# A fused audio tower (tokenizer, linear attention, mixture of experts): light TensorE steps between pieces of the token product, routing spread over more turns, and another order of the first loads

**Trace summary.** One profiled execution on the slowest core, in us unless ns is written; L12 is line 12 of the kernel. 1 busy time (PEld: TensorE's weight loads), 2 busy tenths in 40 slices (PEclk: granted clock), 3 DMA queues, 4 the chain that ended last, 5 costly groups with the idle time before them and its releaser, 6 DMA issues.

```text
span 817.3 us, 10687 instructions
## 1 busy us (share of the span) xinstructions
PE 670.6 (82%) x3508; PEld 335.0 (41%) x3508; DVE 273.8 (33%) x666; ACT 153.7 (19%) x310; POOL 139.8 (17%) x129
## 2 busy tenths in 40 slices
PE   2788898998989765899988978987988878978840
PEld 0234445455444442445534434434434434534410
DVE  4554786866857664211111111111110110200100
ACT  0013313223132223111111011111110110211110
POOL 1022012020120220213121121121221211211010
PEclk9889987978889887899999999999999999999995
DMA  8377360210003054599999999999999999999945
GB/s 293 82 252 251 97 245 24 60 58 26 24 24 108 14 186 156 177 302 298 322 312 317 347 326 322 372 318 337 353 317 336 325 312 362 319 317 331 300 97 103
DMA packets 61929, 186.41 MB, mean 228 GB/s; under 512 B 7083, under 2 KB 7211, under 8 KB 61267
## 3 DMA queue, kind: packets, MB, share of 16 engines
q1 hardware_dynamic: 51939, 162.00, 56.8%
q0 software_dynamic: 9968, 24.14, 13.8%
HBM read 169.20 MB, written 18.87 MB: 230 GB/s over the span
## 4 chain that ended last, share of the span: by engine, by line
DMA 52%; PE 28%; DVE 8%; issue 5%; ACT 3%; SPq 2%; POOL 0%; DVEq 0%; ACTq 0%; POOLq 0%
DMA ring<-in_w_down 19%; DMA ring<-in_w_gate 15%; DMA ring<-in_w_up 13%; PE bank L1191 9%; PE bank L1201 8%; PE bank L1404 3%; DMA work<-in_x 2%; DVE st_h L850 1%; PE bank L1308 1%; PE bank L1261 1%; PE bank L1186 1%; PE bank L1275 1%; DMA out<-work,list_out 1%; DVE hvar L954 1%; PE bank L1425 1%
## 5 line engine op out<-in xcount | busy, mean ns | idle before, releaser
L1404 PE MATMUL bank<-ring,work 128*64 128x352 f32 x992 | 160.0, 468 | 34.3 <-DMA ring<-in_w_up 24.9
L1404 PEld LDWEIGHTS bank<-ring,work 128*64 128x64 f32 x992 | 77.5, 138 | 122.0 <-issue 91.2
L1191 PE MATMUL bank<-wmem,work 128*120 128x512 f32 x256 | 112.4, 596 | 0.7 <-issue 0.7
L1425 PE MATMUL bank<-ring,work 128*64 128x512 f32 x372 | 91.6, 628 | 19.5 <-DMA ring<-in_w_down 13.0
L1146 DVE COPY work<-bank 128x256 f32<-128x256 f32 x32 | 13.6, 424 | 276.0 <-PE bank L1412 276.0
L585 POOL DMA_INDIRECT out<-work,list_out x32 | 50.9, 1592 | 302.4 <-ACT work L771 192.7
L1201 PE MATMUL bank<-wmem,work 128*120 128x512 f32 x128 | 75.6, 750 | 6.8 <-DMA work<-in_x_cols 4.0
L1308 PE MATMUL bank<-wmem,work 128*120 128x352 f32 x256 | 79.8, 465 | 0.0
L542 POOL TENSOR_TENSOR work<-work,seen 120x480 f32<-120x480 f32 x32 | 38.3, 1218 | 209.4 <-ACT work L682 209.3
L1191 PEld LDWEIGHTS bank<-wmem,work 128*120 128x120 f32 x256 | 46.2, 183 | 61.3 <-issue 60.9
L1308 PEld LDWEIGHTS bank<-wmem,work 128*120 128x120 f32 x256 | 46.4, 186 | 26.1 <-issue 1.4
(11 more groups left out here) (141 smaller groups left out, 609.8 us busy)
## 6 DMA issues: line engine op xcount, KB each, us to landing
ring<-in_w_gate SPq DMA_DIRECT2D x62, 704.0 KB, 7.1
ring<-in_w_up SPq DMA_DIRECT2D x62, 704.0 KB, 6.1
ring<-in_w_down SPq DMA_DIRECT2D x62, 512.0 KB, 5.7
ring<-in_w_down SPq DMA_DIRECT2D x31, 384.0 KB, 7.0
work<-in_x SPq DMA_DIRECT2D x8, 480.0 KB, 5.3
work<-in_x_cols SPq DMA_DIRECT2D x8, 480.0 KB, 3.6
wmem<-in_w_tok SPq DMA_DIRECT2D x4, 512.0 KB, 13.1
out<-ring POOLq DMA_DIRECT2D x4, 512.0 KB, 4.9
```

Of the source, the lines that this page charges most:

```text
L1191: ins = pe.matmul(b[0:TILE, 0:cols], of[:, c, :], w[:, c, :], start=(c == 0), stop=(c == n - 1))
L1404: ins = pe.matmul(bank[b][CAP * h:CAP * h + CAP, 0:I], xgT[i][:, c, CAP * h:CAP * h + CAP], w[h][:, c, :], start=(c == 0), stop=(c == KH - 1))
L1425: ins = pe.matmul(bank[4][CAP * h:CAP * h + CAP, :], hT[i][0:w, c, CAP * h:CAP * h + CAP], of, start=(c == 0), stop=(c == len(IC) - 1))
```

**Starting point.**

| what | value |
|---|---|
| time, median of 3 runs | 817.58 us (816.42 to 822.61) |
| the profiled execution, its own time | 818.89 us |
| its span in the profile | 817.3 us |
| TensorE matmul, busy | 670.6 us (82%) |
| TensorE weight load, busy (beside the matmuls) | 335.0 us (41%) |
| VectorE, busy | 273.8 us (33%) |
| ScalarE, busy | 153.7 us (19%) |
| GpSimd, busy | 139.8 us (17%) |
| HBM | 230 GB/s over the span |

**Task.**

```python
# tokenizer: two layer norms around one product
h = layer_norm(layer_norm(x, g1, b1) @ W + b, g2, b2)          # [960, 512]
# attention, 16 heads of 32, inside each sequence of 15
a = layernorm(h)
q, k = feature_map(a @ Wq.T), feature_map(a @ Wk.T)            # per-head layer norm of (x*gamma+beta)
s = where(tril, (q * D**-0.5 @ k.T) ** 2, 0)
h = h + ((s @ v) / (s.sum(-1) + EPS)) @ Wo.T
# 64 routed experts, top 6, at most 64 tokens each, and a shared one
x2 = layernorm(h)
scores = softmax(x2 @ gate_w.T)
topk_w, topk_i = top_k(scores, 6)                              # places in the experts' queues: in order of tokens
y = sum over the 6 of  topk_w * (silu(x2 @ w_gate[e]) * (x2 @ w_up[e])) @ w_down[e]
shared = (silu(x2 @ sw_gate) * (x2 @ sw_up)) @ sw_down
out = h + y + shared
```

**Modification.** The arithmetic stays. On TensorE, a turn's token product (8 chunks of 128) is cut into four pieces of two chunks, and the light steps (transposes, scores, token lists, logits) stand between them; queue places and lists are those of the turns t-2 and t-3, in place of t-1, in other PSUM banks. VectorE and ScalarE follow that order; the last two turns are written out, and the shared expert's tile 0 is worked wholly inside them. At the start the token weights are loaded and folded ahead of wq and wk, tiles 0 to 2 of x have buffers and semaphores of their own, and the columns of tile 1 have a buffer inside ring1.

```diff
+        x_first = [xin, qk.rearrange("p (c q) -> p c q", c=KI), att_mem[:, 0:IN].rearrange("p (c q) -> p c q", c=KI)]
+        xT_first = [xT, ring1[:, 0:KI * TILE].rearrange("p (c q) -> p c q", c=KI)]
...
+        def place_bank(t):
+            return bank[2] if isinstance(t, int) and t + 4 >= TILES else bank[0]
+
+        def list_bank(t):
+            return bank[4] if isinstance(t, int) and t + 3 >= TILES else bank[7]
...
-            sp.dma_start(xin[0:TILE], tile_rows(x, 0, KI)).then_inc(x_in, 16)
+            sp.dma_start(xin[0:TILE], tile_rows(x, 0, KI)).then_inc(x_first_in[0], 16)
             sp.dma_start(gb[:, :, :], gb1).then_inc(small_in, 16)
-            sp.dma_start(gam[:, :], gamma_row.to_broadcast([P, D])).then_inc(gam_in, 16)
-            for i, (w, s) in enumerate(((wq, wq_t), (wk, wk_t))):
-                sp.dma_start(w, s.rearrange("(p c) n -> p c n", p=P)).then_inc(w_qk_in[i], 16)
             for c in range(0, KI, 2):
                 sp.dma_start(wt[:, c:c + 2, :], w_tok[c * P:(c + 2) * P, :].rearrange("(c p) n -> p c n", p=P))\
                     .then_inc(w_tok_in[c // 2], 16)
-            sp.dma_start(xT, columns_of_x(0)).then_inc(xT_in, 16)
-            done(sp, x_mv, 0)
-            sp.dma_start(xin[0:TILE], tile_rows(x, 1, KI)).then_inc(x_in, 16)
+            sp.dma_start(xT, columns_of_x(0)).then_inc(xT_first_in[0], 16)
+            sp.dma_start(x_first[1][0:TILE], tile_rows(x, 1, KI)).then_inc(x_first_in[1], 16)
             sp.dma_start(b_row[0:TILE, :], b_tok.to_broadcast([TILE, HID])).then_inc(rows_in, 16)
+            sp.dma_start(gam[:, :], gamma_row.to_broadcast([P, D])).then_inc(gam_in, 16)
+            sp.dma_start(wq, wq_t.rearrange("(p c) n -> p c n", p=P)).then_inc(w_qk_in[0], 16)
+            sp.dma_start(xT_first[1], columns_of_x(1)).then_inc(xT_first_in[1], 16)
             sp.dma_start(g2r[0:TILE, :], g2.to_broadcast([TILE, HID])).then_inc(rows_in, 16)
             sp.dma_start(b2r[0:TILE, :], b2.to_broadcast([TILE, HID])).then_inc(rows_in, 16)
             sp.dma_start(bet[:, :], beta_row.to_broadcast([TILE, D])).then_inc(rows_in, 16)
+            sp.dma_start(wk, wk_t.rearrange("(p c) n -> p c n", p=P)).then_inc(w_qk_in[1], 16)
             sp.dma_start(wv, wv_t.rearrange("(p c) n -> p c n", p=P)).then_inc(w_v_in, 16)
+            sp.dma_start(x_first[2][0:TILE], tile_rows(x, 2, KI)).then_inc(x_first_in[2], 16)
             done(sp, h_mm, 0)
-            sp.dma_start(xT, columns_of_x(1)).then_inc(xT_in, 16)
-            done(sp, x_mv, 1)
-            sp.dma_start(xin[0:TILE], tile_rows(x, 2, KI)).then_inc(x_in, 16)
+            sp.dma_start(xT, columns_of_x(2)).then_inc(xT_in, 16)
+            done(sp, x_mv, 0)
+            sp.dma_start(xin[0:TILE], tile_rows(x, 3, KI)).then_inc(x_in, 16)
             sp.dma_start(wo, wo_t.rearrange("(c p) n -> p c n", p=P)).then_inc(w_o_in, 16)
             sp.dma_start(gt[:, :, :], gate_t.rearrange("(p c) n -> p c n", p=P)).then_inc(w_o_in, 16)
-            done(sp, h_mm, 1)
-            sp.dma_start(xT, columns_of_x(2)).then_inc(xT_in, 16)
-            done(sp, x_mv, 2)
-            sp.dma_start(xin[0:TILE], tile_rows(x, 3, KI)).then_inc(x_in, 16)
             load_pair(sp, 0, 0)
             def dense_turn(t, columns, rows):
             dense_turn(0, True, True)
             sp.wait_ge(zero_out, ZEROED)
+            done(sp, h_mm, 1)
             load_pair(sp, 1, 1)
             piece(sp, 2, 0, 2)
...
-            def dense_turn(t, first=False, last=False, columns=True, rows=True):
+            def dense_turn(t, first=False, columns=True, rows=True, more=True):
                 k_turned(t)
+                scores_squared(t, range(KH))
+                if rows:
+                    root(0, x_mv, x_sd, t + 3, eps_tok)
                 if not first:
                     x2_turned(t - 1)
                     x2_kept(t - 1)
-                scores_squared(t, (0,))
-                if not first:
                     logits_taken(t - 1)
-                scores_squared(t, (1, 2, 3))
-                if rows:
-                    root(0, x_mv, x_sd, t + 3, eps_tok)
                 if columns:
                     root(1, h_mv, h_sd, t + 2, eps_tok)
-                if not last:
+                if more:
                     qk_squared(t + 1)
                 if columns:
                     root(2, a_mv, a_sd, t + 2, eps)
-                if not last:
+                if more:
                     qk_root(t + 1)
                 if columns:
                     a_normed(t + 2)
+                if not more:
+                    return
                 root(3, r_mv, r_sd, t, eps)
                 x2_normed(t)
-                if not last:
-                    v_taken(t + 1)
+                v_taken(t + 1)
                 if columns:
                     a_turned(t + 2)
...
+
+            s_gated(0, 0)
+            root(3, r_mv, r_sd, TILES - 1, eps)
+            x2_normed(TILES - 1)
+            s_turned(0, 0)
+            x2_turned(TILES - 1)
+            x2_kept(TILES - 1)
+            s_gated(0, 1)
+            logits_taken(TILES - 1)
+            act_.wait_ge(rt, (TILES - 1) * RT_STEPS + RT_CHOICE)
+            nc.scalar.activation(logits[:, :, :], logits[:, :, :], ACT.Exp).then_inc(rt_exp, 1)
+            s_turned(0, 1)
+            s_result(0)
+
...
+            def route_slots(t):
+
...
+                held(v, rt, routed(t, RT_ONE_HOT), carry_v)
+                nc.vector.tensor_scalar(token_no[:, :], token_no[:, :], float(TILE), None, ALU.add).then_inc(rt, 1)
             def route_list(t):
                 done(v, idx_mm, t)
-                nc.vector.tensor_tensor(token[:, :], token[:, :], bank[0][:, 0:EPAIRS], ALU.add).then_inc(list_add, 1)
-                nc.vector.tensor_scalar(token_no[:, :], token_no[:, :], float(TILE), None, ALU.add).then_inc(rt, 1)
+                nc.vector.tensor_tensor(token[:, :], token[:, :], list_bank(t)[:, 0:EPAIRS], ALU.add)\
+                    .then_inc(list_add, 1)
...
                 nc.vector.tensor_tensor(s_a[0:TILE, h, :], s_a[0:TILE, h, :], bank[6][0:TILE, 0:SH], ALU.mult)\
                     .then_inc(sh_ok, 1)
-            def dense_turn(t, first=False, last=False, columns=True, rows=True):
+            def dense_turn(t, rows=True, route=True, lists=True):
                 q_turned(t)
+                if lists:
+                    route_slots(t - 3)
                 if rows:
                     patch_stats(t + 3)
-                if last:
-                    columns_of(0)
-                if not first:
-                    route_mask(t - 1)
-                    route_place(t - 1)
-                if columns:
-                    token_row(t + 2)
-                    token_stats(t + 2)
+                if route:
+                    route_mask(t - 2)
+                if lists:
+                    route_list(t - 3)
+                token_row(t + 2)
+                token_stats(t + 2)
                 if rows:
                     inverse(0, t + 3, x_sd, x_rs)
                 divided(t)
-                if not last:
-                    with_beta(t + 1, 0)
-                if columns:
-                    token_norm(t + 2)
-                if not last:
-                    with_beta(t + 1, 1)
-                if columns:
-                    a_stats(t + 2)
-                if not last:
-                    qk_variance(t + 1)
-                    qk_scaled(t + 1)
+                with_beta(t + 1, 0)
+                token_norm(t + 2)
+                with_beta(t + 1, 1)
+                a_stats(t + 2)
+                if route:
+                    route_place(t - 2)
+                qk_variance(t + 1)
+                qk_scaled(t + 1)
                 residual(t)
                 scale_and_bias(3, t, r_sd, r_rs, r_nb)
-                if not first:
-                    route_list(t - 1)
+
+            def last_turns():
+                t = TILES - 2
+                q_turned(t)
+                route_slots(t - 3)
+                route_mask(t - 2)
+                route_list(t - 3)
+                divided(t)
+                route_place(t - 2)
+                with_beta(t + 1, 0)
+                route_slots(t - 2)
+                with_beta(t + 1, 1)
+                columns_of(0)
+                qk_variance(t + 1)
+                qk_scaled(t + 1)
+                residual(t)
+                scale_and_bias(3, t, r_sd, r_rs, r_nb)
+                route_list(t - 2)
+
+                t = TILES - 1
+                q_turned(t)
+                route_mask(t - 2)
+                divided(t)
+                route_place(t - 2)
+                s_gated(0, 0)
+                route_slots(t - 2)
+                route_mask(t - 1)
+                route_list(t - 2)
+                residual(t)
+                scale_and_bias(3, t, r_sd, r_rs, r_nb)
+                route_place(t - 1)
+                route_slots(t - 1)
             patch_stats(0)
...
-            heads_folded(0, (0, 1))
```

(221 more changed lines are left out.)

26 lines of the change are left out of this document (7 added, 19 removed).

**Outcome.** Change in run time: -3.2%.

| what | before | after |
|---|---|---|
| time, median | 820.1 us (816.42 to 823.91, 4 runs) | 790.23 us (786.3 to 793.77, 4 runs) |
| ratio of the times | | 0.9675, 95% interval 0.9629 to 0.9721 |
| the profiled execution, its own time and its span | 818.89 and 817.3 us | 793.77 and 792.2 us |
| mean granted TensorE clock | 0.92 | 0.944 |
| TensorE matmul busy | 670.6 us | 655.5 us |

The 40 slices of the page after (19.8 us each), two of its rows: the dense stage now shows nines in TensorE's row from slice 5 to 11, and the clock's row has nines there.

What follows compares the result with a forecast made beforehand. The prediction took the DMA engines as the limit once the expert stage has begun, so dense-stage gains reach the end: minus 13, minus 17 and zero sum to minus 30, so 788 us, between 770 and 806.

Steps and rivals of the forecast that it cites:

- the start: Start of the dense stage: two waits for loads of x, 17 us, go; VectorE's folds take back 4: minus 13.
- the turns: Dense-stage turns: the clock stays up, about 5 us back, less TensorE's wait for the keys' copy; 3.4 us over five: minus 17.
- the end of the dense stage: Mostly the last two turns and behind: about 4 us of mask waits return, VectorE's routing mask takes about 4: zero.
- What the dense stage gains reaches the end one to one: Expert stage: DMA-limited and unchanged, so any loss or gain of the dense stage ahead reaches the kernel's end in full.

**Why the prediction was right in size, and where it was off.**

The forecast was 788 us, 30 us below the 817.6 us of the kernel before: minus 13 for the start, minus 17 for the turns and zero for the end of the dense stage. Measured were 790.2 us. The medians lie 29.9 us apart (820.1 for the kernel before); by the ratio of the times, 0.9675, it is some 27 us, and the two profiled executions differ by 25.1. That the size came out so close is partly luck: by the traces the three terms are minus 11, minus 22 and plus 6.9, 26 in all, so that errors in both directions cancel in part.

The main cause of the gain is TensorE's clock in the turns of the dense stage: for nearly the same work TensorE is busy for 156.6 us in turns 1 to 5 of the kernel before and for 136.1 us in those of the kernel after, while the time in which it stands falls only from 11.1 to 9.5 us.

*What the dense stage gains reaches the end one to one.* Held within a few us: the first expert product ends 26.2 us earlier and the span is 25.1 us shorter; with the start alone changed it was 7.2 and 7.3 us. The stage behind that product is not equally long in each execution, though: 466 to 476 us in the traces of the kernels tried here.

*The start gives 13 us: both loads' waits (17) go, the folds of wq and wk take back 4.* The waits went, but the term is too large. The scores of turn 1, behind start and turn 0, begin 11 us earlier, and with only the start changed the kernel took 812.0 us, 0.9923 of before, which is 6.3 us. The wait of 13.5 us did not come back whole: the fold of the token weights begins 9.7 us earlier (at 18.35 in place of 28.08 us), now behind TensorE's sums over these weights. And five of VectorE's six passes over wq and wk, 2.2 to 2.3 us each, now stand in the chain of waits between the first token product and the product of the keys: 11.3 us where 4 were counted. Both are read from the trace; no run left the passes out.

*The turns give 3.4 us each, because the clock stays up: 5 us of half clock come back, less a new wait for the keys.* The mechanism held, and the term came out larger: turns 1 to 5 fall from 167.6 to 145.6 us, 22, or 4.4 a turn. The granted clock of the kernel before is 0.85 in a full turn of 34 us, that of the kernel after 1.00 in turns 1 to 3 and 0.94 and 0.92 in turns 4 and 5; summed over five turns the (1 - clock) x length falls from 22.5 to 4.2 us, by 18. The wait for the token list went, 3.9 us over the five turns. The new wait for the keys is there, 1.1 to 1.8 us a turn and 3.2 us ahead of turn 6. That the clock is a cause by itself was tested: with the spread routing, but the token product joined into one piece behind the logits, the kernel took 820.4 us (1.0021 of the kernel before), and useless products put into the waits of that kernel, which remove no wait, took it to 806.6 us (0.9865), its five turns from 177.1 to 164.3 us and their clock from 0.85 to 0.90 up to 1.00. The Trainium skill ("TensorE: Matmul & The Clock Gate", "HAM oscillation — how this bites in real kernels") describes a matmul loop that waits in each pass, loses the clock in the wait and starts the next pass slow. The trace of the kernel before with the pieces alone agrees: TensorE stood 3.9 us for the mask in a turn, the granted clock fell from 1.00 to 0.50 in that wait, and the head sums behind it ran at 0.50.

What the prediction did not see is that the clock comes back only with the spread routing and a well placed token product together. The product cut into pieces, in the old order of routing, gave 817.8 us, ratio 1.0014: the product was used up ahead of the queue places, TensorE stood 3.7 us a turn for VectorE's mask and lost the clock there. The spread routing with the product joined behind the logits gave 820.4 us, though it had the new start: 25.2 us of waits for ScalarE's copies over five turns, and clocks of 0.85 to 0.90. So the clock stays up because a turn's token product now stands in TensorE's waits for ScalarE, and because the routing mask, a turn later, no longer needs that product to hide it. All that is not the start comes to 2.5 of the 3.25% (ratio 0.9923 with the start alone, 0.9675 with everything). Of the 30.2 us between the joined kernel and the kernel after, 13.8 are the clock (useless products), and the 16.4 left over are put down to the waits, filled with needed work; the ratios make it 12.8 and 15.5.

*The end of the stage comes out even: 4 us of mask waits return, a routing mask on VectorE takes 4.* This step failed: turn 6 and the last stretch, up to the end of the first expert product, grew from 76.3 to 83.1 us, 6.9. The waits for the mask fell from 13.9 to 2.6 us, by 11.3 where 4 were counted, and VectorE's mask of tile 6 put off the last residual by 3.1 us (it starts at 285.09 us, the product that it adds is done at 281.98). But other waits took the place of those, as the last two turns have no token product left to fill them: 7.0 us for ScalarE's copies of the keys (3.2 of them just ahead of this stretch), 3.6 us for those of x2, and 6.1 us for the first gathered rows, where the kernel before had the shared expert's gate and up products. TensorE stands for 20.5 us of this stretch in place of 24.1, so only 3.6 us came back. But its busy time grew by 10.4 us, a term that the prediction left out: the twelve down products of the shared expert's tile 0, 5.6 us, now stand ahead of the first expert product and not behind it, and that product took 7.3 us where it took 4.95, as the clock had fallen in the wait for its rows; the rest are scores at half clock, transposes and lists. With the down products moved into the wait for the rows the first product took 4.95 us again, but the last stretch shortened only by 0.9 us: TensorE then stood 5.2 us longer for VectorE's routing of the last tile, and the down products themselves ran slow, 8.2 us.

Open is how much the pieces add over one whole product in the right place: with the product whole, right behind the transposes of q and k, the kernel took 796.9 us, against 790.2 with the pieces, and the intervals touch.

**What to carry to other kernels.**

Before heavy work is cut up to fill light stretches, count what it was hiding: here the same product hid a 5 us routing mask, and only when the mask had been put off to a later turn could the product be spent on ScalarE's copies and on the clock. Price a wait of a few us on TensorE as the wait plus the half-speed work behind it, and look for it above all where a pipeline runs out of filling, in its last turns. A cheap test of a clock theory is useless work in the waits: if the kernel gets faster by it (here 820.4 to 806.6 us), the clock has a part in the time. And work moved out of one wait can uncover another, as the down products did here.

**What the runs showed of the hardware.**

VectorE's small op that clamps the logits (120 x 64, fp32, in SBUF) takes 0.25 us or 1.2 us. Its eight times in the kernel before (ns, minimum/median/maximum, then first and last start):

```profile
L978 DVE TENSOR_SCALAR choice<-logits_now,best x8: 248/1214/1232, 102.9 to 322.1; 120x64 f32<-120x64 f32 x8
```

The same in the kernel after:

```profile
L997 DVE TENSOR_SCALAR choice<-logits_now,best x8: 248/248/1236, 115.1 to 293.7; 120x64 f32<-120x64 f32 x8
```

Five of the eight are long before, two after. All seven ran while GpSimd masked the scores (in the kernel after 1.24 us at 146.78, with GpSimd busy from 145.61 to 150.29; 0.25 us at 115.12, before GpSimd's mask begins). But two of the short ones did so too: in the kernel before at 238.95 and at 269.66 us, with GpSimd masking from 237.10 to 242.90 and from 268.42 to 273.59. There GpSimd's four ops took 5.07 and 5.05 us, where they took 4.65 to 4.71 beside the long ones. So one of the two engines is held up, and not always the same one. The Trainium skill ("SBUF — State Buffer", "Who interferes with whom") says that ops of this kind (tensor_scalar) can enter a mode that needs a pair of ports shared with GpSimd, held as an exclusive lock, so that one of the two waits. The durations on both engines agree; that this op was in that mode, no run here shows.

The clock of the same code differs from run to run: turns 4 and 5 had 0.94 and 0.92 in the kernel after, and 1.00 in a kernel that differs from it only in the order of its last products, 3.2 us in two turns.
